# Decoder kernel: the diagonal tiles of the recurrence are filled by DMA through DRAM instead of by GpSimd

**Profiler page.** The page is one execution under the profiler, slowest core; times in us unless marked ns, Lnnn a source line. Parts: engine busy times, 40 slices in busy tenths (PEclk is TensorE's granted clock), DMA queues, the critical chain, the costliest instruction groups (busy, mean ns, idle before and its releaser), DMA issues. The chain is left out here.

```text
span 852.6 us, 14789 instructions
## 1 busy us (share of the span) xinstructions
PE 730.3 (86%) x5232; PEld 583.9 (68%) x5232; DVE 529.9 (62%) x1049; ACT 426.1 (50%) x874; POOL 358.5 (42%) x208
## 2 busy tenths in 40 slices
PE   5889997644999487748999989976899999999997
PEld 4677775543789464236677767755788888888886
DVE  5755563766578587359799989937633444434443
ACT  3444543774354366778576777423633333433331
POOL 2610030211053402059999999841134433333333
PEclk9999999676899889969899999999899999999999
DMA  9200000000000001310040301001043434343411
GB/s 338 96 1 2 2 2 1 1 1 1 0 1 1 1 0 24 77 52 1 19 82 2 100 1 51 2 0 33 31 129 107 114 102 125 90 129 94 121 43 49
DMA packets 20754, 43.18 MB, mean 51 GB/s; under 512 B 2331, under 2 KB 11803, under 8 KB 20060
## 3 DMA queue, kind: packets, MB, share of 16 engines
q1 hardware_dynamic: 20700, 42.47, 17.0%
HBM read 41.21 MB, written 1.25 MB: 50 GB/s over the span
## 5 line engine op out<-in xcount | busy, mean ns | idle before, releaser
L1644 DVE TENSOR_TENSOR_SCAN m_h<-m_decay,m_u 128x256 f32<-128x256 f32 x256 | 152.2, 665 | 11.7 <-PE m_u L1693 6.2
L1980 POOL TENSOR_TENSOR e_act<-e_gated,e_share_rows 128x512 f32<-128x512 f32 x48 | 78.8, 1642 | 121.8 <-DVE e_gated L2149 121.8
L1541 ACT ACTIVATE m_decay<-m_deltaT,m_A 128x256 f32<-128x256 f32 x256 | 107.8, 497 | 12.9 <-DVE m_h L1644 12.6
L1609 POOL TENSOR_TENSOR m_h<-m_h,m_C 128x2048 f32<-128x2048 f32 x24 | 109.4, 4579 | 8.9 <-DVE m_h L1644 8.9
L2149 DVE TENSOR_TENSOR e_gated<-e_silu,e_up 128x512 f32<-128x512 f32 x56 | 38.5, 688 | 108.0 <-ACT e_silu L2114 80.8
L1693 PE MATMUL m_u<-m_b_diag,m_dxT 128*128 128x256 f32 x512 | 82.2, 306 | 3.9 <-DVE m_h L1644 3.9
L2114 ACT ACTIVATE e_silu<-e_gate 128x512 f32<-128x512 f32 x56 | 33.6, 600 | 101.8 <-PE e_gate L251 101.8
L1693 PEld LDWEIGHTS m_u<-m_b_diag,m_dxT 128*128 128x128 f32 x512 | 69.4, 198 | 16.5 <-issue 8.5
L1718 PE MATMUL m_y<-m_h,identity 64*64 64x256 f32 x512 | 70.2, 395 | 9.9 <-POOL m_h L1609 9.9
L1718 PE MATMUL m_y_crossed<-m_h,identity 64*64 64x256 f32 x512 | 70.2, 395 | 0.0
L251 PE MATMUL e_out<-e_weights_high,e_act_high 128*128 128x256 f32 x224 | 63.3, 283 | 0.8 <-DVE e_act_low L2185 0.8
(11 more groups left out here) (351 smaller groups left out, 1984.5 us busy)
## 6 DMA issues: line engine op xcount, KB each, us to landing
e_weights<-in_experts SPq DMA_DIRECT2D x28, 384.0 KB, 4.3
m_C<-c_scratch SPq DMA_DIRECT2D x6, 1024.0 KB, 9.3
e_share_rows<-share_scratch SPq DMA_DIRECT2D x16, 384.0 KB, 4.0
e_share_rows<-share_scratch SPq DMA_DIRECT2D x16, 256.0 KB, 3.9
m_wide<-c_scratch SPq DMA_DIRECT2D x2, 1024.0 KB, 8.4
e_share_rows<-share_scratch SPq DMA_DIRECT2D x16, 128.0 KB, 3.2
X<-in_x SPq DMA_DIRECT2D x4, 256.0 KB, 5.3
fsT<-in_fsT SPq DMA_DIRECT2D x1, 1024.0 KB, 7.7
```

The source lines that it names most:

```text
L1541: a = eng.activation(dec[:, k % ND, n, :], keep.delta[:, e, b * S:(b + 1) * S], ACT.Exp, scale=keep.A[:, s:s + 1])
L1609: eng.tensor_tensor(hb[:, at_h, :, :], hb[:, at_h, :, :], keep.C[m % 3], ALU.mult).then_inc(p_r, 1)
L1644: h = eng.tensor_tensor_scan(hb[:, k % NB, n, :], dec[:, k % ND, n, :], inputs[:, n, :], 0.0, ALU.mult, ALU.add)
L1980: eng.tensor_tensor(AC[:, h, :], GU[:, h, :], rows, ALU.mult).then_inc(ac_r.sem, 1)
```

**Timings so far.**

- median of 3 runs: 855.97 us (854.84 to 856.39)
- the profiled execution: 854.82 us, its span 852.6 us
- TensorE busy: 730.3 us, 86%
- VectorE busy: 529.9 us, 62%
- ScalarE busy: 426.1 us, 50%
- GpSimd busy: 358.5 us, 42%
- mean granted TensorE clock: 0.936 of full

**Task.**

```python
delta = softplus(x @ W_d1.T @ W_d2.T + b_d2)      # (4, 256, 512)
Bt = x @ W_Bm.T                                   # (4, 256, 16)
Ct = x @ W_Cm.T
def step(h, inp):                                 # h: (4, 512, 16)
    x_t, d_t, b_t, c_t = inp
    h = exp(d_t[:, :, None] * A) * h + (d_t * x_t)[:, :, None] * b_t[:, None, :]
    y = einsum('ben,bn->be', h, c_t)
    return (h, y)
_, ys = scan(step, h0, ...)                       # over the 256 tokens
y = (ys + x * W_D) * silu(skip);  return resid + y @ W_out.T
```

**Modification.** The GpSimd multiplication by `comb` that filled the diagonal blocks is gone. A DRAM region for each batch and half of the partitions is zeroed in the first attention layer (8 transfers). SyncE writes B's values into it at the end of each half of `scan_inputs`, with rows of ROW + 4 values, so that they lie on diagonals when it is read with rows of ROW values. The blocks are then loaded from DRAM in quarters of a batch, two transfers each: batch 0 in `scan_inputs`, the others in `scan`. TensorE waits for each quarter in the first channel tile. The split weights of `scan_inputs` now lie in the second of the two block buffers, and SyncE waits for the second half's writes only in `scan`.

```diff
 # attention, SyncE, after the weights
+            diag.zero(eng, dram["zeros"])
 # scan_inputs
+        room = keep.M[:, 1, ...]      # w_high and w_low lie there
 # scan_inputs, SyncE
             for i in range(2):
                 bc_r.now(eng, i, 0)
                 at = slice(i * HALF, (i + 1) * HALF)
-                eng.dma_start(keep.c_dram[:, at], bc[NS:2 * NS, at]).then_inc(bc_out, 16)
-                eng.wait_ge(bc_out, 16 * (i + 1))
+                eng.dma_start(keep.c_dram[:, at], bc[NS:2 * NS, at]).then_inc(keep.bc_out, 16)
                 if i == 0:
+                    eng.wait_ge(keep.bc_out, 16)
                     for m in range(2):
                         keep.load_c(eng, m)
+                    eng.wait_ge(keep.diag.zeroed, 16 * 2 * B)
+                bt_r.now(eng, i, 1)
+                for b in range(2 * i, 2 * i + 2):
+                    keep.diag.write(eng, b, keep.bT)
+                if i == 0:
+                    eng.wait_ge(keep.diag.written, 16 * 4)
+                    keep.load_m(eng, 0)
+class Diagonals:
+    def __init__(self, nc):
+        self.dram = nc.dram_tensor("diag_scratch", (B, 2, TB * (ROW + NS // NQ)), F32, kind="Internal").ap()
+    ...
+    def zero(self, eng, zeros):
+        for b in range(B):
+            for g in range(2):
+                eng.dma_start(self.region(b, g).rearrange("(t f) -> t f", t=TB),
+                              zeros.to_broadcast((TB, ROW + NS // NQ))).then_inc(self.zeroed, 16)
+    def write(self, eng, b, bT):
+        n = NS // NQ
+        for g in range(2):
+            places = self.region(b, g).rearrange("(t f) -> t f", t=TB)[:, 0:ROW].rearrange("t (c s) -> t c s", c=NQ * NBLK)
+            eng.dma_start(places[:, :, 0:n], bT[g * TB:(g + 1) * TB, b, :, :, :].rearrange("p q k n -> p (q k) n"))\
+               .then_inc(self.written, 16)
 # Keep
+    def load_m(self, eng, b):
+        for q in range(NQ):
+            for g in range(2):
+                rows = self.diag.region(b, g)[0:TB * ROW].rearrange("(t f) -> t f", f=ROW)[:, q * ROW // NQ:(q + 1) * ROW // NQ]
+                eng.dma_start(self.M[g * TB:(g + 1) * TB, b % 2, q, :, :].rearrange("p k f -> p (k f)").bitcast(F32), rows)\
+                   .then_inc(self.m_in[b % 2][q], 16)
 # scan, SyncE
-            eng.dma_start(comb[:, :], dram["comb"]).then_inc(comb_in, 16)
             keep.load_c(eng, 2)
+            keep.load_m(eng, 1)
+            eng.wait_ge(keep.bc_out, 32)
+            eng.wait_ge(keep.diag.written, 16 * 2 * B)
             for m in range(3, 2 * B):
                 b, half = (m - 3) // 2, (m - 3) % 2
+                if half and b + 2 < B:
+                    eng.wait_ge(u_r, (b + 1) * KE * NQ)
+                    keep.load_m(eng, b + 2)
                 eng.wait_ge(p_r, (b * KE + KE - 1) * 2 + half + 1)
                 keep.load_c(eng, m)
 # scan, GpSimd
-            eng.wait_ge(comb_in, 16)
-            diagonals(0, 0)
             product(2)
-            diagonals(0, 1)
             ...
-                if b + 1 < B and j % 8 in (2, 4):
-                    diagonals(b + 1, j % 8 // 2 - 1)
 # scan, TensorE
-                if e == 0 and q % 2 == 0:
-                    eng.wait_ge(m_r, 2 * b + q // 2 + 1)
+                if e == 0:
+                    eng.wait_ge(keep.m_in[b % 2][q], 32 * (b // 2 + 1))
```

More of the change, by code:

```diff
@@ L48 @@
 NQ = 4
+ROW = S * NS
 @contextmanager
@@ L317, in load_weights, with attention @@
         eng.dma_start(tile[(slice(None),) * len(tile.shape)], dram[name]).then_inc(sem, 16)
-def attention(nc, nm, w, split, dram):
+def attention(nc, nm, w, split, dram, diag):
     with ExitStack() as ctx:
@@ L1219, in scan_inputs @@
         x = SplitX(nm, sb, "m")
-        w_high, w_low = ({name: sb(f"{name}_{n}", [P, KD, EI], F32R) for name in ("m_in", "m_skip")} for n in ("high", "low"))
+        room = keep.M[:, 1, :, :, :].rearrange("p q k f -> p (q k f)").rearrange("p (a b k e) -> p a b k e", a=2, b=2, k=KD)
+        w_high, w_low = ({name: room[:, a, n, :, :] for n, name in enumerate(("m_in", "m_skip"))} for a in range(2))
         w_high_ready, w_low_ready = nm.sems.new("m_w_high"), nm.sems.new("m_w_low")
@@ L1226, in scan_inputs @@
         ez = lambda e: XR[:, e, :, :].rearrange("p h f -> p (h f)")
-        bc = sb("m_bcT", [2 * NS, T])
+        bc = keep.bc
         b_parts = sb("m_b_parts", [NS, 2 * NBLK, 2, TB], F32R)
@@ L1238, in scan_inputs @@
         ms_ready, rms_ready, xr_ready = sem("m_ms"), sem("m_rms_r"), sem("m_xr_r")
-        a_ready, padded, bc_out = sem("m_a"), sem("m_pad"), sem("m_bc_out")
+        a_ready, padded = sem("m_a"), sem("m_pad")
         (in_ps, sk_ps, d1_ps, d2_ps, bc_ps, cin_r, x2_r, gt_r, d1_r, bc_r, az_r, ez_r, lz_r, cv_r, tap_r, rz_r,
@@ L1442, in _, with region, __init__ @@
                     delta(i, e)
+class Diagonals:
+    def __init__(self, nc):
+        self.dram = nc.dram_tensor("diag_scratch", (B, 2, TB * (ROW + NS // NQ)), F32, kind="Internal").ap()
+        self.zeroed = nc.alloc_semaphore("m_diag_zeroed")
+        self.written = nc.alloc_semaphore("m_diag_written")
+    def region(self, b, g):
+        return self.dram[b:b + 1, g:g + 1, :].rearrange("a c f -> (a c f)")
+    def zero(self, eng, zeros):
[9 more added lines that the diff above has]
+               .then_inc(self.written, 16)
 class Keep:
-    def __init__(self, ctx, nc, w):
+    def __init__(self, ctx, nc, w, diag):
+        self.diag = diag
         sb, _ = buffers(ctx, nc)
@@ L1459, in __init__ @@
         self.c_in = [nc.alloc_semaphore(f"m_c_in{i}") for i in range(3)]
+        self.M = sb("m_b_diag", [P, 2, NQ, NBLK, TB * n], F32R)
+        self.m_in = [[nc.alloc_semaphore(f"m_diag_in{i}_{q}") for q in range(NQ)] for i in range(2)]
+        self.bc = sb("m_bcT", [2 * NS, T])
+        self.bc_out = nc.alloc_semaphore("m_bc_out")
         self.c_dram = nc.dram_tensor("c_scratch", (NS, T), F32, kind="Internal").ap()
@@ L1483, in scan @@
         hb = sb("m_h", [P, NB, NN, S])
-        M = sb("m_b_diag", [P, 2, NQ, NBLK, TB * NN], F32R)
+        M = keep.M
         ST = sb("m_dxT", [P, KE, NBLK, 2, P], F32R)
-        comb = sb("m_comb", [P, TB])
         room = nm.XN[:, :, :, :].rearrange("p b h f -> p (b h f)")
@@ L1497, in scan @@
         sem = lambda n: nm.sems.new(n)
-        dec_r, u_r, h_r, p_r, y_r, m_r = (sem(f"m_{n}_r") for n in ("decay", "u", "h", "p", "y", "diag"))
+        dec_r, u_r, h_r, p_r, y_r = (sem(f"m_{n}_r") for n in ("decay", "u", "h", "p", "y"))
         dx_r, twice_r, high_r, low_r, tp_r = (sem(f"m_{n}") for n in ("dx_r", "dx_twice", "dxT_high", "dxT_low", "dxT_ps_r"))
-        yT_r, o_r, x_r, comb_in = (sem(f"m_{n}") for n in ("yT_r", "o_r", "x_r", "comb_in"))
+        yT_r, o_r, x_r = (sem(f"m_{n}") for n in ("yT_r", "o_r", "x_r"))
         part_r, whole_r, swapped = (sem(f"m_{n}") for n in ("y_part_r", "y_whole_r", "y_swap_r"))
@@ L1758, in _, with selective_scan @@
                 out_product(B - 1, h, LAST_O[h], range(KE - 1, KE))
-def selective_scan(nc, nm, w, dram):
+def selective_scan(nc, nm, w, dram, diag):
     with ExitStack() as ctx:
-        keep = Keep(ctx, nc, w)
+        keep = Keep(ctx, nc, w, diag)
         scan_inputs(nc, nm, w, dram, keep)
@@ L2213, in build @@
         late = weights(ctx, nc, LATE)
+        diag = Diagonals(nc)
         with ExitStack() as parts:
@@ L2219, in build @@
                 w = weights(first, nc, EARLY) | late
-                attention(nc, nm, w, split, dram)
+                attention(nc, nm, w, split, dram, diag)
                 nm.sems.next_phase()
@@ L2228, in build @@
         for phase in PHASES[:max(upto - 3, 0)]:
-            phase(nc, nm, late, dram, *([out] if phase is experts else []))
+            phase(nc, nm, late, dram, *([out] if phase is experts else [diag] if phase is selective_scan else []))
             nm.sems.next_phase()
@@ L2248, in layout @@
     out = {
-        "comb": (np.arange(P)[:, None] % TB == np.arange(TB)[None, :]).astype(np.float32),
+        "zeros": np.zeros((1, ROW + NS // NQ), np.float32),
         "part_masks": np.where(low_rows, -1, 0).astype(np.float32),
```

**After the run.** Change in run time: -0.77%.

The changed kernel takes 849.99 us (median of 8 runs, 845.34 to 852.09), the kernel before, run beside it, 856.18 us (8 runs, 854.84 to 859.59): a ratio of 0.9923 with a 95% interval of 0.9901 to 0.9946, that is 6.2 us less. On another chip the same pair gave 0.9958 (0.9940 to 0.9975), 852.37 against 856.49 us. The profiled execution took 851.54 us, its span 849.4 us.

A forecast was written before the change was run, and what follows sets the result against it. The prediction took GpSimd to set the recurrence's pace, with VectorE bounding the gain: 855.97 - 5 (fills removed) + 3 (barrier) = 854.0 us, range 849.5 to 859.

The forecast's parts named there:

- GpSimd bounds the stretch, VectorE bounds the gain: Recurrence, 440 to 500 us: GpSimd, busy all 60 us, sets the pace; VectorE, busy 56.5, limits what removing fills buys.
- The size of that gain, 5 us: Recurrence: of 11.7 us idle ahead of VectorE's scans, 6.2 ended by TensorE, 5 us was taken as gain.
- The start of the recurrence gains nothing: Start of the recurrence: the third transposition waits for VectorE's split, not the fill, so 0 us is gained.
- The barrier, 3 us: Barrier before the recurrence: four write issues at 0.35 us, 1.4 us, plus 1.5 us for first-half writes landing late.
- The other side, 859 us: Barrier: 16-byte pieces take 20 us to land, barrier 7 to 8 us later, first inputs wait; slower overall had chance 0.33.
- Zeroing costs nothing: Attention layer: zeroing the DRAM regions runs beside it and should add 0 us.

**Why the prediction was right in its sign and too small in its size.**

The main cause: GpSimd set the pace of the recurrence, and it lost 21.8 us of fills there. From the first scan to the last, the stretch went from 178.3 to 167.9 us, and leaving six of the eight fills out of the old kernel, with no transfer added, gave the same 167.8 us and 9.5 us of the kernel's time. Dummy multiplications in place of the fills, beside all the new transfers, made the stretch 184.0 us. Against the gain stand 4.7 us, in another execution 5.7, at the barrier between the input stage and the recurrence, where SyncE issues four writes of B's values before it may pass. Moving only these writes behind the barrier took the wait from 6.5 to 0.8 us and the kernel from 852.4 to 846.2 us.

- **GpSimd bounds the stretch, VectorE bounds the gain.** Right. In the middle of the recurrence (160 us) GpSimd had waited for scans twice, 1.2 us in sum; after the change it waits there (150 us) 19 times, 12.6 us in sum, and VectorE's 289 instructions fill 164.1 of 167.9 us.
- **The size of that gain, 5 us.** Wrong by half: it was 10.4 us. The step that failed is the discount. The prediction took 11.7 us of idle time ahead of the scans and cut it to 5, because part of it was ended by issue and decays, and because TensorE had only 2.5 us in 60 to spare. The idle time that VectorE really had, stretch less busy, was 12.7 us, and 3.9 us are left. These 8.9 us and 1.5 us less of busy time are the 10.4. Of the waits ended by TensorE 1.0 us remains of 6.2; the "issue" share fell from 2.8 to 1.8 and the decays' from 1.4 to 0.5, so these shrank as well. TensorE's busy time was no limit: from 440 to 500 us it went from 57.5 to 60 of 60 us busy while it started 5% more products (595 for 568). Here the busy time of overlapping products held slack that the share did not show.
- **The start of the recurrence gains nothing, as the third transposition waits for VectorE's split and not for a fill.** Right: from the barrier to the first scan it took 11.05 us before and after, and this transposition waited 2.93 us for the split in both.
- **The barrier, 3 us.** Right mechanism, wrong size, and wrong within the sum: 1.4 us were for four issues and 1.5 us for the first half's writes and loads. The four issues took 4.8 us. The price of 0.35 us was that of a transfer of 32 KB in rows of 256 bytes; of the writes, 1024 pieces of 16 bytes each, three took 0.61 to 0.67 us and one 2.69. So about 1.3 us of the error is the price of an ordinary issue (an estimate: four at 0.67 make 2.7 us) and 2 us is the one issue that was held, for a reason that no run shows. The other part cost nothing: the first half's writes landed 4.7 to 6.0 us after their issue, and SyncE was through with the loads at 364.6 us, before the last copy of B at 366.3.
- **The other side, 859 us, by small pieces that take 20 us to land.** It did not come: none of the eight writes took more than 7.1 us to land. What the writes cost here was the issuer's time.
- **Zeroing costs nothing.** Not refuted: with the zeroing alone added, the kernel before took 1.0016 of its time (0.9989 to 1.0043).

The two misses were of opposite sign, 5.4 us too little gain and 1.7 to 2.7 us too little cost, so the forecast of 2.0 us less stands against 6.2 us on one chip and 4.1 on another. That it came this near is partly luck: with the gain right and the barrier at its 3 us, the sum would have been 848.6 us, below the range of 849.5 to 859. Scans and barrier make -5.7 us in the profiled execution, which as a whole was 3.2 us shorter; the other 2.5 us lie ahead of the layer's last copies (1.2) and behind the scans (1.3), the latter at a granted clock of 0.91 for 1.00, and no run ties them to the change.

The Trainium skill, Perfetto Trace Analysis, section "What 'DMA-bound' means", says that the window of a transfer on the issuing engine's track is the generation of its descriptors, not the movement of data, and that large descriptors are what helps there. The trace agrees that the bytes moved do not set this window: a write of 16 KB in 16-byte pieces held SyncE for 0.61 to 0.67 us, and once for 2.69, while a load of 1024 KB held it for 0.37. That larger descriptors would help here was not tried.

**What to carry to other kernels.**

When several engines stand within a few per cent, take the gain from the next engine's own idle time (stretch less busy, 12.7 us here), less the small gaps that will stay (3.9 us here), and do not discount it again by the busy share of a pipelined TensorE. Do not price the issue of a transfer by its bytes, nor by an issue of another shape, allow for single issues that take several times the usual, and see what the issuer still has to issue ahead of a barrier: what was issued behind it cost nothing here. Moving work from the engine that set the pace to a queue with time to spare paid here, although the kernel moves 17 MB more.

**What the runs showed of the hardware.**

Four writes of 16 KB in 16-byte pieces took SyncE 4.0 to 4.6 us in the first half, while the loads of C were still under way (107 to 151 GB/s), and 4.8, 5.7 and 5.8 us ahead of the barrier, while the first blocks were loaded. Issued behind the loads of the next blocks they took 10.5 and 11.7 us. The median issue was 0.67 to 0.69 us in every run; the longest single ones took 2.7 to 5.5 us. What holds these was not tried, and small pieces are not needed for it: eight loads of 256 KB took SyncE 5.0 us (0.6 us each) with the DMA queues free, and 10.9 us with the writes and a load of 1024 KB just ahead of them, one of the eight 4.0 us.

The transfers of the blocks did not slow the scans: with 71 GB/s beside them the 256 scans were busy for 151.5 us, with 31 GB/s for 152.2 us.

GpSimd took 4.57 us for a product of two dense operands of 128 x 2048 (fp32), and 3.63 us for one of the same size with operands read by broadcast.
